# Attention layer as straight per-graph turns with five graphs under way, input loaded in pieces, table clearing moved into the power layer

## The edit

The load of `x` is split into eight DMAs, and VectorE takes the statistics of each piece as it lands. The zeros are written by 16 DMAs, one in each turn of the power layer, on the queue that also loads its adjacency; the table stage and its closing stage go away. The attention stage is unrolled: every turn of the program starts one graph and carries up to five graphs at different steps. Scores are formed by VectorE straight from PSUM with the mask added in the same operation, ScalarE normalises the input, the exponentials are not summed on ScalarE and the rows are not divided by their sum: the sum comes out of the product as a column of ones, and the following layernorm takes its square into epsilon. Statistics, square roots (in batches of eight graphs) and the affine step run inside the same stage, thirteen turns behind at most; GELU, the addition to `x` (GpSimd for 12 of 16 groups) and the statistics of the new `x` close it. The core of the diff (the old attention code, which goes away whole, is above):

```diff
 def load_inputs(nc, core, x):
...
+    PIECES = 8
+    EACH = TILES // PIECES
     with Stage(nc, "load") as st:
-        loaded = st.sem("x_loaded")
+        loaded = [st.sem(f"x_loaded{k}") for k in range(PIECES)]
         zeroed = st.sem("identity_zeroed")
         with st.block() as block:
             @block.sync
             def _(sp):
-                sp.dma_start(core.x[:], x.rearrange("b (h p) d -> p (b h) d", p=P)).then_inc(loaded, 16)
-                sp.wait_ge(loaded, 16)
+                for k in range(PIECES):
+                    some = x[k * EACH // HALVES:(k + 1) * EACH // HALVES, :, :]
+                    sp.dma_start(core.x[:, k * EACH:(k + 1) * EACH, :], some.rearrange("b (h p) d -> p (b h) d", p=P)).then_inc(loaded[k], 16)
+
+            @block.vector
+            def _(dve):
+                nc.vector.memset(core.zeros[:], 0.0)
+                for k in range(PIECES):
+                    dve.wait_ge(loaded[k], 16)
+                    for t in range(k * EACH, (k + 1) * EACH):
+                        nc.vector.bn_stats(core.parts[:, t, :], core.x[:, t, :])
...
+CLEARED = B // 2
...
 def power_graph_block(nc, core, adj_t, w_t, conv_w, conv_b):
...
-        passed = st.sem("pool_passed")
+        passed, cleared = st.sem("pool_passed"), st.sem("rows_cleared")
+        rows = core.sorted_in.rearrange("n d -> (n d)").rearrange("(a p f) -> a p f", a=CLEARED, p=P)
...
                         sp.wait_ge(prod[POWERS - 1], freed(i * 2 + s))
                         sp.dma_start(a_t[s][:], adj_t[i * 2 + s, :, :].rearrange("(h p) n -> p h n", p=P)).then_inc(adj_loaded[s], 16)
+                    sp.dma_start(rows[i, :, :], core.zeros[:]).then_inc(cleared, 16)
+                sp.wait_ge(cleared, 16 * CLEARED)
...
-def start_tables(nc, core, st):
...
-def finish_tables(nc, st, written, count):
...
 def attention_block(nc, core, adj, w, w_t, a2, gamma, beta):
...
+    BATCH = 8
+    GROUP = 4
+    POOLED = 12
+    GROUPS = TILES // GROUP
+    with Stage(nc, "attend") as st:
+        attended = st.sb("attended", [P, TILES, D + 1])
...
+        wh = [st.sb(f"one_wh_s1{s}", [P, HALVES, D + 2]) for s in range(3)]
+        e = [st.sb(f"e{s}", [P, HALVES, N]) for s in range(2)]
...
+        def tiles_of(batch):
+            return slice(batch * BATCH * HALVES, (batch + 1) * BATCH * HALVES)
...
+                for n in range(B):
+                    if n >= 3:
+                        sp.wait_ge(masked_ready, n - 2)
+                    sp.dma_start(adj_sb[n % 3][:], adj[n, :, :].rearrange("(h p) n -> p h n", p=P)).then_inc(adj_loaded[n % 3], 16)
...
+            @block.gpsimd
+            def _(pool):
+                for n in range(B):
+                    pool.wait_ge(adj_loaded[n % 3], 16 * (n // 3) + 16)
+                    if n >= 3:
+                        pool.wait_ge(s_taken, n - 2)
+                    nc.gpsimd.tensor_scalar(masked[n % 3][:], adj_sb[n % 3][:], 0.0, MASKED, ALU.is_le, ALU.mult).then_inc(masked_ready, 1)
+                for g in range(POOLED):
+                    pool.wait_ge(gelu_ready, g + 1)
+                    here = core.x[:, g * GROUP:(g + 1) * GROUP, :]
+                    nc.gpsimd.tensor_tensor(here, here, attended[:, g * GROUP:(g + 1) * GROUP, 1:], ALU.add).then_inc(x_pooled, 1)
+
...
+                mm = nc.tensor.matmul
...
+                def scores(n):
+                    pe.wait_ge(y_t_ready, n + 1)
...
+                    for h in range(HALVES):
+                        last = mm(ps_w[n % 2][:, h * (D + 1):(h + 1) * (D + 1)], y_t[n % 2][:, h * P:(h + 1) * P], w_sb[:, 0:D + 1], start=True, stop=True)
+                    last.then_inc(wh_ps, 1)
+                    if n >= 2:
+                        pe.wait_ge(s_taken, n - 1)
+                    mm(ps_s[n % 2][:, 0:N], wa2[:], y_t[n % 2][:], start=True, stop=True).then_inc(s_ps, 1)
+
+                def turn_y(n):
...
+                    for h in range(HALVES):
+                        last = nc.tensor.transpose(ps_y[:, h * P:(h + 1) * P], y[n % 3][:, h, :], core.ident[:])
+                    last.then_inc(y_ps, 1)
+
+                def turn_p(n):
+                    pe.wait_ge(p_ready, n + 1)
...
+                    for j in range(HALVES):
+                        for h in range(HALVES):
+                            last = nc.tensor.transpose(ps_p[n % 2][:, j * N + h * P:j * N + (h + 1) * P], e[n % 2][:, h, j * P:(j + 1) * P], core.ident[:])
+                    last.then_inc(p_ps, 1)
+
+                def product(n):
+                    pe.wait_ge(p_t_ready, n + 1)
...
+                    for h in range(HALVES):
+                        for j in range(HALVES):
+                            last = mm(ps_o[:, h * (D + 1):(h + 1) * (D + 1)], p_t[n % 2][:, j, h * P:(h + 1) * P], wh[n % 3][:, j, 0:D + 1],
+                                      start=j == 0, stop=j == HALVES - 1)
+                    last.then_inc(out_ps, 1)
...
+                for n in range(B + 2):
+                    if n < B:
+                        scores(n)
+                    if n + 1 < B:
+                        turn_y(n + 1)
+                    if 0 <= n - 1 < B:
+                        turn_p(n - 1)
+                    if n >= 2:
+                        product(n - 2)
+
+            @block.scalar
+            def _(act):
+                a_ = nc.scalar.activation
...
+                def normalise(n):
...
+                    for h in range(HALVES):
+                        t = n * HALVES + h
+                        last = a_(y[n % 3][:, h, :], core.x[:, t, :], ACT.Identity, bias=minus[:, t:t + 1], scale=core.rstd[:, t:t + 1])
+                    last.then_inc(y_ready, 1)
+
+                def keep_y_t(n):
+                    act.wait_ge(y_ps, n + 1)
...
+                    nc.scalar.copy(y_t[n % 2][:], ps_y[:, 0:N]).then_inc(y_t_ready, 1)
+
+                def exponentials(n):
+                    act.wait_ge(e_ready, n + 1)
+                    for h in range(HALVES):
+                        last = a_(e[n % 2][:, h, :], e[n % 2][:, h, :], ACT.Exp, bias=low[n % 2][:, h:h + 1])
+                    last.then_inc(p_ready, 1)
+
+                def keep_out(n):
+                    act.wait_ge(out_ps, n + 1)
+                    nc.scalar.copy(attended[:, n * HALVES:(n + 1) * HALVES, :].rearrange("p h d -> p (h d)"),
+                                   ps_o[:, 0:HALVES * (D + 1)]).then_inc(out_kept, 1)
+
+                def keep_wh(n):
+                    act.wait_ge(wh_ps, n + 1)
...
+                    nc.scalar.copy(wh[n % 3][:, :, 1:D + 2], ps_w[n % 2][:, 0:HALVES * (D + 1)].rearrange("p (h d) -> p h d", h=HALVES)).then_inc(wh_ready, 1)
+
+                def keep_p_t(n):
+                    act.wait_ge(p_ps, n + 1)
...
+                    nc.scalar.copy(p_t[n % 2][:], ps_p[n % 2][:].rearrange("p (h n) -> p h n", h=HALVES)).then_inc(p_t_ready, 1)
+
+                act.wait_ge(minus_ready, 1)
+                normalise(0)
+                normalise(1)
+                keep_y_t(0)
+                for n in range(B + 5):
+                    if 0 <= n - 1 < B:
+                        exponentials(n - 1)
+                    if n < B:
+                        keep_wh(n)
+                    if 0 <= n - 1 < B:
+                        keep_p_t(n - 1)
+                    if 0 <= n - 3 < B:
+                        keep_out(n - 3)
+                    if n >= 12 and (n - 12) % BATCH == 0:
+                        k = (n - 12) // BATCH
+                        act.wait_ge(variance_ready, k + 1)
+                        a_(root[:, tiles_of(k)], root[:, tiles_of(k)], ACT.Sqrt).then_inc(root_ready, 1)
+                    if n + 2 < B:
+                        normalise(n + 2)
+                    if n + 1 < B:
+                        keep_y_t(n + 1)
+                for g in range(GROUPS):
+                    act.wait_ge(z_ready, (g + 1) * GROUP // HALVES)
+                    here = attended[:, g * GROUP:(g + 1) * GROUP, 1:]
+                    a_(here, here, ACT.Gelu).then_inc(gelu_ready, 1)
+
+            @block.vector
+            def _(dve):
+                v = nc.vector
...
+                def variance(k):
...
+                    statistics.join()
+                    statistics.mark(v.tensor_tensor(mean[:, of], even[:, :, 1], odd[:, :, 1], ALU.add))
...
+                    v.scalar_tensor_tensor(root[:, of], square[:, of], LN_EPS, root[:, of], ALU.mult, ALU.add).then_inc(variance_ready, 1)
+
+                def affine(n):
+                    if n % BATCH == 0:
+                        k = n // BATCH
+                        dve.wait_ge(root_ready, k + 1)
+                        normal.step(v.reciprocal(rstd[:, tiles_of(k)], root[:, tiles_of(k)]))
+                    here = [attended[:, t, 1:] for t in range(n * HALVES, (n + 1) * HALVES)]
+                    for h in range(HALVES):
+                        t = n * HALVES + h
```

(185 more changed lines are left out.)

216 lines of the change are left out of this document (removed).

## The computation

```python
x = x + _L0_gnn_ref(_layernorm(x), adj, W, conv_w, conv_b)     # powers of the row-normalised adjacency
...
def _L3_gnn_ref(h, adj, W, a, gamma, beta):
    Wh = jnp.matmul(h, W)
    s1 = jnp.einsum('bnf,f->bn', Wh, a[:F_out, 0])
    s2 = jnp.einsum('bnf,f->bn', Wh, a[F_out:, 0])
    e = s1[:, :, None] + s2[:, None, :]
    e = jnp.where(e > 0, e, 0.2 * e)
    e = jnp.where(adj > 0, e, -9e15)
    h_prime = jnp.matmul(jax.nn.softmax(e, axis=2), Wh)
    ...                                   # layernorm of h_prime with gamma, beta, then GELU
x = x + _L3_gnn_ref(_layernorm(x), adj, W, a, gamma, beta)
```

## The kernel as it stood

| quantity | value |
| --- | --- |
| time, median of 3 runs | 3441.68 us (3440.5 to 3443.09) |
| the profiled execution: its own time, its span | 3444.31 us, 3442.7 us |
| TensorE matmul, share of the span busy | 73% |
| VectorE / ScalarE / GpSimd busy | 58% / 40% / 26% |
| mean granted TensorE clock, share of full speed | 0.854 |
| first instruction of the power layer on `x` (VectorE) | at 71.25 us |
| attention: first weight DMA issued, statistics of norm7 complete | at 2331.88 us, at 2660.17 us |

### Profiler output for the unedited kernel

One profiled execution on the slowest core, in us unless ns is written; L12 is line 12 of the kernel. 1 busy time (PEld: TensorE's weight loads), 2 busy tenths in 40 slices (PEclk: granted clock), 3 DMA queues, 4 the chain that ended last, 5 costly groups with the idle time before them and its releaser, 6 DMA issues. The chain is left out here.

```text
span 3442.7 us, 61108 instructions
## 1 busy us (share of the span) xinstructions
PE 2529.3 (73%) x17102; PEld 2163.2 (63%) x17102; DVE 1999.7 (58%) x7175; ACT 1382.2 (40%) x4097; POOL 886.2 (26%) x884
## 2 busy tenths in 40 slices
PE   1873999356579489999998589944530898958777
PEld 1763989345579477777776489944430674437777
DVE  3676355343635878888887624444458793336623
ACT  0531777211169352222222156635641563223433
POOL 0115764400063400000000476362212231022100
PEclk9985999667579799999999599976765899968899
DMA  5130444200424222333331233321100121000034
GB/s 199 55 105 37 135 127 110 78 14 0 107 90 125 71 96 90 113 109 132 127 115 55 66 114 113 95 79 45 37 18 11 68 97 59 0 15 0 0 120 128
DMA packets 243762, 271.71 MB, mean 79 GB/s; under 512 B 41284, under 2 KB 193860, under 8 KB 243524
## 3 DMA queue, kind: packets, MB, share of 16 engines
q1 hardware_dynamic: 221764, 222.66, 20.5%
q0 software_dynamic: 21760, 46.18, 4.4%
HBM read 183.81 MB, written 81.27 MB: 77 GB/s over the span
## 5 line engine op out<-in xcount | busy, mean ns | idle before, releaser
L654 ACT ACTIVATE top_hidden<-top_ps_up,top_b_up 128x128 f32<-128x128 f32 x960 | 274.8, 369 | 102.8 <-PE top_ps_up L583 97.1
L1522 PE MATMUL _scan_ps_reset_candidate<-x,ident 128*128 128x256 f32 (+1 forms) x822 | 260.8, 402 | 1.8 <-PEq L84 1.8
L583 PE MATMUL top_ps_up<-top_rows_t,top_w_up_here 128*128 128x128 f32 x1920 | 259.1, 279 | 0.8 <-ACT top_rows_t L637 0.7
L591 PE MATMUL top_ps_out<-top_w_down,top_hidden 128*128 x1920 | 253.5, 275 | 1.9 <-DVE top_out L823 1.8
L532 POOL DMA_INDIRECT top_rows_back<-sorted_out,top_slot x192 | 189.1, 985 | 207.7 <-DMA sorted_out<-top_out 125.7
L583 PEld LDWEIGHTS top_ps_up<-top_rows_t,top_w_up_here 128*128 128x128 f32 x1920 | 237.9, 195 | 2.2 <-ACT top_rows_t L637 1.6
L591 PEld LDWEIGHTS top_ps_out<-top_w_down,top_hidden 128*128 128x128 f32 x1920 | 233.6, 192 | 2.6 <-issue 2.6
L510 POOL IOTA top_expert_number_int<- 128x8 int32 x2 | 0.3, 138 | 903.2 <-POOLq L84 903.2
L823 DVE TENSOR_TENSOR top_out<-top_ps_out,top_b_down 128x128 f32<-128x128 f32 x240 | 69.6, 290 | 228.2 <-PE top_ps_out L591 226.1
L583 PE MATMUL glu_ps_up<-glu_rows_t,glu_w_up_here 128*128 128x128 f32 x1408 | 190.8, 279 | 7.3 <-DVE glu_hidden L813 4.6
L583 PEld LDWEIGHTS glu_ps_up<-glu_rows_t,glu_w_up_here 128*128 128x128 f32 x1408 | 173.3, 194 | 10.4 <-ACT glu_rows_t L637 8.6
(11 more groups left out here) (487 smaller groups left out, 6771.3 us busy)
## 6 DMA issues: line engine op xcount, KB each, us to landing
recur_adj_adj<-adj_band_scaled SPq DMA_DIRECT2D x32, 896.0 KB, 4.6
slice_weights<-make_sw SPq DMA_DIRECT2D x32, 512.0 KB, 2.6
spread_sw<-slice_weights SPq DMA_DIRECT2D x32, 512.0 KB, 3.6
recur_scan_push_adj<-in_push_adj SPq DMA_DIRECT2D x62, 256.0 KB
top_rows<-sorted_in SPq DMA_DIRECT2D x120, 128.0 KB
sorted_out<-top_out SPq DMA_DIRECT2D x120, 128.0 KB
recur_adj_adj<-in_far_adj SPq DMA_DIRECT2D x28, 512.0 KB, 4.3
sorted_in<-table_zeros SPq DMA_DIRECT2D x20, 576.0 KB
```

The lines of the kernel that those rows point to most:

```text
L583: last = nc.tensor.matmul(ps_u[n % 2][:, c * P:(c + 1) * P], w_here[n % 2][:, c * P:(c + 1) * P], g_t[n % 2][:], start=True, stop=True)
L591: last = nc.tensor.matmul(ps_o[n % 2][:, 0:D], hid[n % 3][:, c * P:(c + 1) * P], wd[:, bass.ds(expert[n] * (HC * D) + c * D, D)], start=c ...
L654: last = nc.scalar.activation(hid[n % 3][:, c * P:(c + 1) * P], ps_u[n % 2][:, c * P:(c + 1) * P], ACT.Relu, bias=bu[:, bass.ds(expert[n] ...
L1522: return nc.tensor.matmul(out, lhs, rhs, start=start, stop=stop, skip_group_check=True)
```

## Timing with the edit

Change in run time: -3.2%.

The changed kernel takes 3331.18 us (median of 4 runs, 3329.38 to 3333.49) against 3441.54 us before: a ratio of 0.968, 95% interval 0.9664 to 0.9695, or 110 us less. The forecast was 3360 us with a range of 3330 to 3388, so the time lies just inside the range, 29 us under the likeliest value.

A forecast was written before the change was run, and what follows sets the result against it. The prediction took a serial chain through ScalarE, TensorE and VectorE to bound attention's turns, with the gain behind the loop. 3441.7 - 42 (start) - 40 (attention) = 3360 us, 8 in 10 between 3330 and 3388.

The forecast's parts named there:

- The start would save 42 us: Start: table writes and statistics leave the path, 40 us off, and 2 us for a stage fewer.
- the writes of zeros that were moved under the power layer as free: Power layer: zeros moved under it are gone from the path; no cost for them is counted.
- A turn of the new attention loop is a serial chain: Attention loop: ScalarE and TensorE, then VectorE, in series; 6.3 us a turn, 7.5 with the affine step.
- The 6.9 us a graph: Old attention loop: no engine is full in 220 us, so 6.9 us per graph is waiting along a chain.
- The affine step inside a turn costs its full time: Attention loop: 7.5 us in the 19 turns that also hold the affine step, 6.3 us in the other 13.
- The loop would take 232 us, 12 more than before: Attention loop: 13 x 6.3 + 19 x 7.5 = 224, about 232 us with four batches of statistics, against 220.
- the way through ScalarE and TensorE at 3 us: Attention turn: two exponentials about 0.9, transposes 0.7 to 1.05, copies 0.56 and about 0.4, hand-overs; together 3 us.
- scores, leaky step and maximum at 2.7 us: Attention turn, VectorE: three passes at 0.7 to 0.98 us, about 2.7 us with statistics of 0.5.
- Behind the loop 47 us would be left of 99: Behind the attention loop: thirteen affine turns about 24, last additions and statistics about 21, 47 with the closing step.
- Two table switches in every turn as the way to slower: Attention: ScalarE switching twice a turn, about 1.3 us each, gives back 82 us; 3455 us with low clock; slower 0.03.
- the 82 us forecast: Whole kernel: 42 us off at the start and 40 in attention, 12 slower in the loop and 52 faster behind.

## Afterwards

### Why the prediction was nearly right, and which step missed

The changed kernel took 3331.18 us where 3360 us (3330 to 3388) had been forecast. The main cause of the 110 us that it gained is the attention layer: with that layer alone changed the kernel took 3370.5 us, 72 us less than the kernel before. By the traces, counted to the last attended row in both kernels, the steps over the graphs (the loop) fell from 220.3 to 205.3 us and what follows them from 98.6 to 41.0 us. The start gave the other 39 us.

- *The start would save 42 us.* The first work of the power layer came 41.9 us earlier, and behind that layer, where the stage that closed the table had been, another 1.6 us went. But the forecast took the writes of zeros that were moved under the power layer as free, and this step failed: the layer went from 151.9 to 160.6 us, first to last product with the adjacency, and the loads of the adjacency landed in 3.6 us where they had landed in 2.9 us. With the zeros issued only after those loads had been used it was 153.6 us, near the 151.9 and 154.8 us of the two kernels that write no zeros there, and the whole kernel 8 us faster, 3322.9 us. The Trainium skill says (DMA: Bandwidth & Descriptors, section Issuing engines are not separate DMA queues) that DMAs run on the same 16 DMA engines and interleave there, whichever engine starts them; the landing times here agree.
- *A turn of the new attention loop is a serial chain, VectorE to ScalarE to TensorE to ScalarE and back to VectorE.* This held. VectorE stood 79.9 us in 29 turns for the copied output of three graphs back. With its statistics taken four graphs back instead, that wait vanished and the kernel took 3262.5 us, 69 us less. So "five graphs under way" gave far less overlap than the number suggests. (The 6.9 us a graph that the forecast calls waiting in the old loop are the whole time of a graph, 220 us by 32, of which ScalarE worked 4.1 us; no sum uses them.)
- *The affine step inside a turn costs its full time.* This held: with all affine steps behind the loop, the loop fell from 196 to 177 us, the rest rose from 49 to 75 us, and the kernel took 3335.5 us, no less than with the steps inside.
- *The loop would take 232 us, 12 more than before.* This step failed, in its sign too. Up to the last maximum of VectorE the loop took 196 us, and 205 us up to the mark by which it had taken 220 us before. The chain was the right one, and its terms were sized too long: the way through ScalarE and TensorE at 3 us measured 2.58 us, statistics at 0.5 us measured 0.40 us, and scores, leaky step and maximum at 2.7 us measured 2.31 us. These terms add up to 6.2 us and not to the 6.3 us used, which is 3 us more over 32 turns. A turn was thus 6.47 us and not 7.5 us with the affine step, and about 5.3 us and not 6.3 us without. The forecast took VectorE's passes at up to 0.98 us, from one of 0.98 us at 2359.30 us in the old loop. When it began, GpSimd was already running its mask:

```profile
2358.75 2.30 POOL L1798 TENSOR_SCALAR attention_allow<-attention_adj 128x512 f32<-128x512 f32 x1 [9.86 <-DVE attention_minus_max L1927]
```

In the new order VectorE's leaky step, at 2409.73 us, begins 0.12 us ahead of GpSimd's mask; VectorE takes 0.69 us and GpSimd 2.35 us (1.92 us in the old loop with no such pass beside it). The Trainium skill (SBUF — State Buffer, section Who interferes with whom) says that a VectorE instruction with two SBUF inputs contends with a GpSimd instruction that reads SBUF, and that issue order decides who blocks; these rows agree with it. What made a turn shorter than the 6.9 us that a graph took in the old loop, no run isolates.

- *Behind the loop 47 us would be left of 99.* Measured 49.2 us from the last maximum, but the terms missed and made up for one another, which is luck. The last additions and statistics took 15 us for 21. The thirteen affine steps took 26 us for 24, a figure that no row gives: at 1.17 us each they would take 15 us, but three of them ran beside GpSimd's additions and took 4.5 to 4.8 us each. The last three graphs took another 8 us to leave the chain, which was in no term. That this part became so short fits VectorE's work there, which fell from 85.6 to 40.2 us, counted from the last attended row: statistics and most affine steps moved into the turns, where the loop pays for them, and 12 of 16 additions moved to GpSimd. No run takes these parts one by one.
- *Two table switches in every turn as the way to slower.* Did not happen: Exp, Copy and Identity ran without a load between them. Loads of 1.28 us stand only before the first Exp, around the square roots taken in batches, and before GELU.

By the traces the gain was 114.9 us, 33 us more than the 82 us forecast: the loop was 36 us shorter than its 232 us, the zeros cost about 9 us that the forecast did not have, and the unedited layers between the two parts ran 7 us shorter. By the median times the gain was 110 us: the profiled execution of the kernel before was 2.8 us slower than its median, that of the changed kernel 1.8 us faster. These 4.6 us are spread between executions and may be much of the 7 us, which lie over all four stretches from one layer to the next (1.2 to 2.3 us each). With the attention part alone changed the same layers were about 5.5 us shorter too; no run isolates it. That 3331.18 us lies within the range is luck as well: two misses ran against each other, and with the zeros as cheap as the forecast took them the kernel took 3322.9 us, below 3330.

### What to carry to other kernels

Count the depth of a pipeline by its waits, not by its buffers: when an engine opens a turn by waiting for something that another engine does late in the same turn, the turn is serial whatever else is under way. Look for that wait first, since moving the consumer one turn further back (one number here) was worth 69 us, nearly two thirds as much as the whole change. Work moved into such a turn is not hidden if its engine is a link of the chain, and a background DMA is better issued after the loads that the next step waits for have landed than right behind them: here that gave back 7 of the 8.7 us that it had cost.

### What the runs showed of the hardware

The granted TensorE clock followed the chain. It was 0.74 of full speed on average, over two levels (0.50 and 1.00 in other stretches of this trace), in the loop of 195.9 us, in which TensorE waited in every turn; 0.80 in the loop of 176.6 us of the kernel with the affine steps behind it; and 0.96 when the same 612 recorded matmuls came in 130.5 us, with the statistics one graph later. Their busy time was 129.15, 116.94 and 90.48 us. So in this kernel taking out a wait between other engines also made the matmuls faster.

VectorE's affine passes beside GpSimd's additions were stretched. In the kernel with the affine steps behind the loop, two passes of 128x128 took 0.61 us alone, and 1.54 us when an addition on GpSimd began beside them:

```profile
2487.83 0.61 DVE L1956 SCALAR_TENSOR_TENSOR attend_attended<-attend_attended,attend_mean,attend_gamma 128x128 f32<-128x128 f32 x2
...
2488.47 1.54 DVE L1960 SCALAR_TENSOR_TENSOR attend_attended<-attend_attended,attend_rstd,attend_beta 128x128 f32<-128x128 f32 x2
2488.66 1.20 POOL L1804 TENSOR_TENSOR x<-x,attend_attended 128x512 f32<-128x512 f32 x1 [29.42 <-ACT attend_attended L1928]
```

In the changed kernel, where twelve additions followed one another without a gap, two passes beside them took up to 2.52 us:

```profile
2505.15 2.52 DVE L1956 SCALAR_TENSOR_TENSOR attend_attended<-attend_attended,attend_mean,attend_gamma 128x128 f32<-128x128 f32 x2
2505.15 14.21 POOL L1804 TENSOR_TENSOR x<-x,attend_attended 128x512 f32<-128x512 f32 x12 [31.60 <-ACT attend_attended L1928]
```
